# Delta-rule recurrence in a layer-1 block: by columns with two VectorE operations a step, decayed products on GpSimd, gate projections inside the first chunk

**Profiler page.** How to read it: one execution, slowest core, us unless ns; L and a number is a source line. 1 busy time by engine, 2 the same in 40 slices (tenths; PEclk the granted TensorE clock), 3 DMA queues, 4 the chain that set the end, 5 groups by cost and what they waited for, 6 DMA issues and landing times. The chain is left out here.

```text
span 1419.1 us, 18540 instructions; the slowest of 8 cores (1401.4 to 1419.1 us)
## 1 busy us (share of the span) xinstructions
PE 1216.1 (86%) x6692; PEld 799.7 (56%) x6723; DVE 1006.2 (71%) x1957; ACT 462.4 (33%) x718; POOL 515.8 (36%) x457
## 2 busy tenths in 40 slices
PE   4899989999999979997999999755777776898857
PEld 3475675675766757555666666423555453366612
DVE  3587685686696986569676667857898993677831
ACT  2131231232222232222222222225687792631011
POOL 2344343343444534324343334226544541051200
PEclk9899999999999989998999999988999997998979
DMA  8788988979657546313899946477888887985000
GB/s 231 222 219 204 256 241 210 244 238 279 172 162 195 141 117 213 104 45 104 256 281 276 275 143 194 105 234 267 278 270 264 288 284 266 346 247 197 1 5 4
DMA packets 186282, 286.54 MB, mean 202 GB/s; under 512 B 16264, under 2 KB 117256, under 8 KB 186064
## 3 DMA queue, kind: packets, MB, share of 16 engines
q1 hardware_dynamic: 171648, 256.76, 61.4%
q10 hardware_dynamic: 14544, 28.59, 6.9%
HBM read 219.62 MB, written 65.71 MB: 201 GB/s over the span
## 5 line engine op out<-in xcount | busy, mean ns | idle before, releaser
L337 PE MATMUL banks<-kv_w_hi,kv_ctxT_hi 128*128 128x512 f32 x808 | 341.5, 423 | 25.7 <-POOL kv_ctxT_lo L403 17.2
L337 PE MATMUL banks<-kv_w_hi,kv_ctxT_lo 128*128 128x512 f32 x808 | 322.3, 399 | 0.0
L337 PE MATMUL banks<-kv_w_lo,kv_ctxT_hi 128*128 128x512 f32 x808 | 321.8, 398 | 0.0
L418 POOL TENSOR_TENSOR kv_kn<-kv_kn,kv_ks 128x512 f32<-128x512 f32 (+1 forms) x101 | 106.1, 1051 | 383.3 <-DVE kv_kn L467 383.3
L337 PEld LDWEIGHTS banks<-kv_w_hi,kv_ctxT_hi 128*128 128x128 f32 x808 | 155.7, 193 | 90.7 <-issue 62.7
L396 ACT CAST kv_k<-kv_r 128x512 bf16<-128x512 f32 (+1 forms) x101 | 62.1, 615 | 382.5 <-DVE kv_r L475 382.5
L403 POOL TENSOR_TENSOR kv_ctxT_lo<-kv_ctxT,kv_ctxT_hi 128x512 fp32r<-128x512 f32 (+1 forms) x101 | 132.0, 1307 | 147.0 <-ACT kv_ctxT_hi L373 147.0
L337 PEld LDWEIGHTS banks<-kv_w_hi,kv_ctxT_lo 128*128 128x128 f32 x808 | 155.1, 192 | 36.3
L337 PEld LDWEIGHTS banks<-kv_w_lo,kv_ctxT_hi 128*128 128x128 f32 x808 | 156.1, 193 | 28.8 <-issue 1.0
L1672 POOL TENSOR_TENSOR ca_values<-ca_values,ca_v_scale_inv 128x1088 f32<-128x1088 f32 (+1 forms) x48 | 118.9, 2482 | 113.4 <-DMA ca_values<-v_d 103.2
L459 DVE TENSOR_TENSOR kv_kn<-banks,kv_bias 128x512 f32<-128x512 f32 (+1 forms) x101 | 69.3, 686 | 105.7 <-PE banks L337 105.4
(11 more groups left out here) (398 smaller groups left out, 1905.8 us busy)
## 6 DMA issues: line engine op xcount, KB each, us to landing
kv_ctxT<-ctxT SPq DMA_DIRECT2D x50, 512.0 KB, 9.9
v_d<-kv_values SPq DMA_DIRECT2D x25, 1024.0 KB, 8.3
kA_d<-kv_k SPq DMA_DIRECT2D x50, 512.0 KB, 8.0
common<-ctxT SPq DMA_DIRECT2D x24, 1024.0 KB, 16.3
common<-ctx ACTq DMA_DIRECT2D x48, 512.0 KB
common<-kA_d SPq DMA_DIRECT2D x45, 512.0 KB, 6.1
ca_values<-v_d SPq DMA_DIRECT2D x40, 544.0 KB, 5.6
kB_d<-kv_k SPq DMA_DIRECT2D x25, 512.0 KB, 10.1
```

The lines of the kernel that those rows point to most:

```text
L337: last = self.env.nc.tensor.matmul(bank, a[:, c, :], b[:, c, f], start=c == 0 and m == 0, stop=c == ND - 1 and m == 2)
L418: nc.gpsimd.tensor_tensor(heads, heads, repeat(self.ks[j % 2][0:n, 0, :].rearrange("p (h a) -> p h a", a=1), 2, HD), ALU.mult).then_inc(se ...
```

**Old kernel.**

| | us |
|---|---|
| median of 3 runs | 1428.73 |
| lowest and highest of them | 1418.80, 1433.49 |
| time of the profiled execution | 1420.82 |
| its span on the slowest core (core 4) | 1419.1 |
| spans of the 8 cores | 1401.4 to 1419.1 |
| busy over the span: PE, DVE, ACT, POOL | 1216.1, 1006.2, 462.4, 515.8 |

**Task.**

```python
def step(S, t):                       # ks = k * D ** -0.5
    q_t, k_t, v_t, a_t, b_t = t
    y = jnp.einsum('bhvk,bhk->bhv', S, k_t)
    err = y - v_t
    S = a_t[..., None] * S - (b_t[..., None] * err)[..., None] * k_t[:, :, None, :]
    o = jnp.einsum('bhvk,bhk->bhv', S, q_t)
    return (S, o)
...
a = jax.nn.sigmoid(x @ Wa + ba).reshape(b, t, H, D)
beta = jax.nn.sigmoid(x @ Wb + bb)
o = _delta_scan(q, k, v, a, beta)
mu = jnp.mean(o, axis=-1, keepdims=True)
var = jnp.mean(jnp.square(o - mu), axis=-1, keepdims=True)
o = (o - mu) * jax.lax.rsqrt(var + LN_EPS) * ln_g + ln_b
g = jax.nn.sigmoid(x @ Wg).reshape(b, t, H, D)
o = (o * g).reshape(b, t, H * D)
return o @ Wo
```

**Modification.** The recurrence goes by columns. For step r, one matmul brings column r of both products (of the later steps of the chunk, and of the outputs) to all partitions, ScalarE copies it to SBUF, and GpSimd multiplies it by the decay from r to each later step, except for the last column of each chunk and the first three of chunks two to four, which VectorE multiplies itself at the border between chunks. A step of VectorE is then one product of the whole column (keys and outputs interleaved, 32 x (16 - l) elements for the l-th step of a chunk) with the value of step r, and one addition into all later values and outputs of the chunk; the addition of one step is waited for by the product of the next. The table of decays is built by GpSimd from a, for which the units are now in the order a, k, q, v, g; the table of the last chunk is built in chunk two. The two gate units are projected, transposed and put through the sigmoid inside chunk one, so eight units come before the recurrence in place of nine or ten. The weights' ring, the places and the start times of the experts' loads change: two of the five places are loaded only once the last step's product is done. The layer norm's gain is folded into the matmul that spreads the deviations, and its separate multiplication goes away. Lines that only rename are left out below; the old loop over steps (L2393 to L2447) is replaced as a whole.

```diff
-    UNITS = [(m, s) for m in "vkqag" for s in range(2)]
+    UNITS = [(m, s) for m in "akqvg" for s in range(2)]
     FIRST, RING = 4, 6
+    SLOTS = (0, 1, 2, 3, 4, 5, 0, 1, 4, 5)
+    D_LAST = 6144
...
-        kq = before("kq").rearrange("p (i h t) -> p i h t", i=2, h=HH)
-        v, a, gate = sb("v", [P, HH, T]), sb("a", [P, HH, T]), sb("gate", [P, HH, T])
+        kq = before("kq").rearrange("p (i h t) -> p i h t", i=3, h=HH)
+        vo = sb("v_and_o", [P, HH, 2, T + 1])
...
+        def decay(eng, r):
+            n, l = divmod(r, L)
+            e_ = e_col(l)[:, :, :, 1:]
+            d_ = repeat(d_col(n, l).rearrange("p h (i t) -> p h i t", i=1)[:, :, :, 1:], 2, 2)
+            return eng.tensor_tensor(e_, e_, d_, ALU.mult)
...
+        GATE_AT = {3: 0, 8: 1}
+        GATE_T_AT = {6: 0, 11: 1}
         BUILT = 7
-        CONV = [u for u, (m, _) in enumerate(UNITS) if m in "qkv"]
+        BY_VECTOR = 3
+        def by_vector(r):
+            return r >= L and r % L < BY_VECTOR
+        def by_pool(r):
+            return sum(q_ % L < L - 1 and not by_vector(q_) for q_ in range(r + 1))
+        def blocks_at(t):
+            return [q_ for q_ in range(N_BLOCKS) if (q_ if q_ < NG else 2 * q_ - 2) == t]
...
+                sp.wait_ge(lin_full, MAIN)
+                next_weights.begin(sp, (1,))
+                sp.wait_ge(lin_full, len(UNITS))
                 sp.dma_start(wo[:], ins["L1_attn_Wo"].rearrange("(h p) n -> p h n", p=P)).then_inc(wo_loaded, 16)
-                sp.wait_ge(lin_full, len(UNITS))
-                next_weights.begin(sp, range(3))
                 sp.wait_ge(linT_full, len(UNITS))
                 sp.wait_ge(zb_ready, N_BLOCKS)
-                next_weights.begin(sp, (3, 4))
+                next_weights.begin(sp, (0, 4))
+                sp.wait_ge(e_used, T)
+                next_weights.begin(sp, (2, 3))
...
-                    pe.wait_ge(ks_ready, 2)
-                    pe.wait_ge(act_ready, len(CONV))
-                    pe.wait_ge(betaB_ready, 1)
+                    pe.wait_ge(kb_ready, 1)
+                    pe.wait_ge(act_ready, 4)
+                    pe.wait_ge(beta_in, 1)
                     for h in range(HH):
-                        for i in range(2):
-                            last = nc.tensor.matmul(by_step[i * C:(i + 1) * C, h, :], kq[:, i, h, :], kq[:, 0, h, :], start=True, stop=True)
+                        last = nc.tensor.matmul(by_step[:, h], kq[:, 0, h, :], kq[:, 1:3, h, :], start=True, stop=True)
                     last.then_inc(gh_full, 1)
...
+                def row(r):
+                    n, l = divmod(r, L)
+                    if r >= 2:
+                        pe.wait_ge(e_in, r - 1)
+                    at = n % 2 * L
+                    nc.tensor.matmul(row_ps[r % 2][:, 0:2 * HH * (L - l)].rearrange("p (h i t) -> p h i t", h=HH, i=2),
+                                     env.ident[0:C, r:r + 1].broadcast_to([C, P]), gh[0:C, :, :, at + l:at + L], start=True, stop=True).then_inc(row_full, 1)
...
+                for r in range(L):
+                    row(r)
                 for t in range(T):
                     n, l = divmod(t, L)
-                    row(t)
-                    if BLOCKS_FIRST <= t - BLOCKS_AT < N_BLOCKS:
-                        block_product(t - BLOCKS_AT)
-                    if n == 1 and l == 0:
-                        pe.wait_ge(linT_used, len(UNITS))
-                        pe.wait_ge(zb_in, N_BLOCKS)
                     if n and l == 0:
+                        if n == 1:
+                            pe.wait_ge(gate_used, len(GATE))
                         pe.wait_ge(c_done, n)
                         coefs_transposed([n - 1])
                         pe.wait_ge(cT_ready, 2 * n - 1)
                         pe.wait_ge(zb_ready, NG * len([b for b in BLOCKS if b[1] <= n]))
                         brought(n, [n - 1]).then_inc(z_full, 1)
+                    for q_ in blocks_at(t):
+                        block_product(q_)
+                    if t + L < T:
+                        row(t + L)
+                    if n == 0 and l in GATE_AT:
+                        i = GATE_AT[l]
+                        pe.wait_ge(*((conv_used, len(CONV)) if i == 0 else (lin_ready, MAIN + 1)))
+                        project(GATE[i], linT_ps[0])
+                    if n == 0 and l in GATE_T_AT:
+                        i = GATE_T_AT[l]
+                        if i:
+                            pe.wait_ge(gate_used, i)
+                        transposes(GATE[i], linT_ps[1])
...
+                def row_copied(r):
+                    l = r % L
+                    act.wait_ge(row_full, r + 1)
+                    if r >= L:
+                        act.wait_ge(e_used, r - L + 1)
+                    nc.scalar.copy(e_col(l).rearrange("p h i t -> p (h i t)"), row_ps[r % 2][:, 0:2 * HH * (L - l)]).then_inc(e_in, 1)
...
+                nc.gpsimd.memset(cf[:, :, :, L - 1:L], 1.0).then_inc(tails_ready, 1)
+                pool.wait_ge(a_ready, len(A))
+                pool.wait_ge(tails_ready, 1)
+                for s in range(L - 2, -1, -1):
+                    st(nc.gpsimd.tensor_tensor(cf[:, :, :, s], cf[:, :, :, s + 1], a_n[:, :, :, s + 1], ALU.mult))
+                pool.sem_inc(tails_ready, 1)
+                pool.wait_ge(lin_full, len(A) + 2)
+                for s in range(L):
+                    last = nc.gpsimd.memset(d_cols(s)[:, :, :, 0:1], 1.0)
+                st(last)
+                for s in range(L - 2, -1, -1):
+                    st(nc.gpsimd.tensor_tensor(d_cols(s)[:, :, :, 1:], d_cols(s + 1), repeat(a_n[:, 0:NCH - 1, :, s + 1:s + 2], 3, L - 1 - s), ALU.mult))
+                def whole_decay(n):
+                    nc.gpsimd.tensor_tensor(pa[:, :, of(n)], d_col(n, 0), repeat(a[:, :, n * L:n * L + 1], 2, L), ALU.mult).then_inc(pa_ready, 1)
...
+                def decayed(r):
+                    if r % L == L - 1 or by_vector(r):
+                        return
+                    pool.wait_ge(e_in, r + 1)
+                    decay(nc.gpsimd, r).then_inc(e_ready, 1)
+                for r in range(L):
+                    decayed(r)
+                whole_decay(1)
+                whole_decay(2)
...
+                        decayed(t + L)
+                    if n == 1:
+                        s = L - 1 - l
+                        if l == 0:
+                            pool.wait_ge(lin_full, MAIN)
+                            for s in range(L):
+                                last = nc.gpsimd.memset(d_col(NCH - 1, s)[:, :, 0:1], 1.0)
+                            st(last)
+                        else:
+                            st(nc.gpsimd.tensor_tensor(d_col(NCH - 1, s)[:, :, 1:], d_col(NCH - 1, s + 1), repeat(a[:, :, (NCH - 1) * L + s + 1:(NCH - 1) * L + s + 2], 2, L - 1 - s),
+                                                       ALU.mult))
+                        if s == 0:
+                            whole_decay(NCH - 1)
...
+                        nc.vector.scalar_tensor_tensor(kq[:, 1], kq[:, 0], -1.0, betaB[:], ALU.mult, ALU.mult).then_inc(kb_ready, 1)
                 dve.wait_ge(gh_full, 1)
-                nc.vector.tensor_tensor(gh[0:C], by_step[0:C], over_t(nbeta[:], T), ALU.mult).then_inc(gh_k_ready, 1)
+                dve.wait_ge(cleared, 1)
+                for half in range(2):
+                    lanes = slice(half * HALF, (half + 1) * HALF)
+                    if half:
+                        dve.wait_ge(gh_q_ready, 1)
+                    dst = gh[lanes, :, 0, :].rearrange("p h (n l) -> p h n l", l=L)[:, :, :, 0:L - 1]
+                    src = by_step[lanes, :, 0, half * HALF:(half + 1) * HALF].rearrange("p h (n l) -> p h n l", l=L)[:, :, :, 1:]
+                    nc.vector.tensor_copy(dst, src).then_inc(gh_k_ready, 1)
+                dve.wait_ge(act_ready, len(CONV))
+                v_ = vo[:, :, 0, 0:T]
...
-                for t in range(T):
-                    n, l = divmod(t, L)
...
+                def product(n, l):
+                    r = n * L + l
                     if l == L - 1:
+                        dve.wait_ge(e_in, r + 1)
+                    elif not by_vector(r):
+                        dve.wait_ge(e_ready, by_pool(r))
+                    u_ = repeat(repeat(vo[:, :, 0:1, r:r + 1], 2, 2), 3, L - l)
+                    t_ = tmp[:, 0:2 * HH * (L - l)].rearrange("p (h i t) -> p h i t", h=HH, i=2)
+                    nc.vector.tensor_tensor(t_, e_col(l), u_, ALU.mult).then_inc(e_used, 1)
+                    dve.wait_ge(e_used, r + 1)
+                    sums = vo[:, :, :, r + 1:(n + 1) * L + 1]
+                    return tick(nc.vector.tensor_tensor(sums, sums, t_, ALU.add))
+                dve.wait_ge(v_ready, 1)
+                dve.wait_ge(tails_ready, 2)
+                done = 0
+                for n in range(NCH):
+                    if n:
+                        for l in range(BY_VECTOR):
```

(69 more changed lines are left out.)

383 lines of the change are left out of this document (172 added, 211 removed).

**Estimate beforehand.** The prediction took VectorE's recurrence chain (98.5 us) to bound the stage; cut to 79 us, it gave -19, with +3 for a later start and -0.4 for the layer norm about -16.5 us: 1412 us, range 1402 to 1426.

**Effect.** The edit cost 2.0% of the run time.

The changed kernel took 1467.66 us as a median, against 1423.76 us for the kernel before in the same rounds. Two of the changed kernel's four executions in those rounds had one die at a lower clock and took 1481.41 and 1560.70 us, so the comparison goes by the others: the ratio is 1.020, with a 95% interval of 1.013 to 1.027. That is about 28 us slower (18 to 39 by the interval), where the forecast was 1412 us, some 16.5 us faster.

The account below looks back on a forecast made before the run.

Parts of the forecast that it names:

- the recurrence bounds the stage, and that its time goes straight to the end: Delta-rule stage: the recurrence, a VectorE chain of 98.5 us, is its only work; whatever is taken from it shortens the kernel.
- the two late loads of expert weights: Experts behind the recurrence: the two late loads should land before their experts come up; no cost in the sum.
- a VectorE operation costs 0.2 us plus 1.04 ns a column: Recurrence steps: two such operations a step over 4,352 columns a chunk, 15.5 us a chunk, 62 for four.
- 15.5 forecast: Each chunk's steps on VectorE: 32 x 0.20 + 2 x 4,352 x 1.04 ns = 15.5 us.
- a way to slower: GpSimd's strided products at twice the estimate: recurrence about 108 us, start slips 8, end near 1446; slower by over 1%: 0.09.
- 0.4 us plus 1.3 ns a column: Estimated cost of a GpSimd product in the recurrence, from 0.49 us at 64 columns and 0.73 at 256.
- the start slips by 3 us: Ahead of the first step: last SiLU comes later behind eight units, but gates no longer stand between; 3 us of loss.
- a border costs 5 us: Between chunks: coefficients' product 0.45, way through TensorE and ScalarE 3.3, four additions about 1.3; 5 us, 15 for three.
- 79 were forecast: Whole recurrence: 62 us for four chunks, 15 for three borders, 2 of stall for GpSimd's work in chunk two.
- the 19 us forecast for the recurrence: Gain claimed for the recurrence: 79 us in place of 98.5, 19 less.

**Why the prediction was wrong.**

**That the recurrence bounds the stage, and that its time goes straight to the end: right.** From its last step to the end the kernel is 1.4 us faster than before (18.4 and 41.4 us against 19.5 and 41.7), and the two late loads of expert weights cost nothing. The recurrence itself went from 98.4 to about 125 us, and the way to it from 59 to 69 us. That is all of the stage's loss of 35 us.

**That a VectorE operation costs 0.2 us plus 1.04 ns a column: right alone, wrong beside GpSimd.** In chunk four, where GpSimd has little to do, the 16 steps took 16.0 us against 15.5 forecast. In the first three they took 22.6, 23.9 and 20.2 us, and an operation over 480 columns up to 1.35 us in place of 0.66. Both operations of a step read two inputs from SBUF, and GpSimd's products read SBUF at the same time; in the old loop the two products with a row from PSUM, and the two sums, had at most one SBUF input. With GpSimd's new multiplications made over one head of 16 (the other 15 are then not decayed), the two operations fell from 74.6 to 61.0 us in all, the way to the first step from 68.9 to 61.6 us, and the stage from 253 to 243. I had a way to slower in which GpSimd's own products were too slow; they were not (0.77 us on average, where 0.4 us plus 1.3 ns a column gives about 0.7), it was what they did to VectorE. That path would have ended at 1446 us, and the kernel came near it, but by another way: that is chance.

**That the start slips by 3 us: mis-sized, it slipped by 10.** The additions of the convolution grew from 676 to 966 ns each (12.2 to 17.4 us for 18) while GpSimd built its tables, and the norm's own operation over 512 columns from 0.58 to 3.13 us while GpSimd cleared two tiles at the start of the stage. With both nearly undone, the rows over 128 partitions and GpSimd's multiplications over one head, the first step came after 58.0 to 59.2 us on six of eight cores, as before the change (63.7 on two), so the order of the units cost nothing that the runs show on these six.

**That a border costs 5 us: the step that failed most.** The three took 24.3, 9.3 and 8.9 us, 27.5 us more than forecast. I had counted TensorE's way through the border as it was, from idle, and had not summed what now stands in its queue ahead of it: 32 rows, nine blocks of products and two gate units between the first row and the first border. TensorE was busy without a break for 47 us there, 30 of them at 1.2 GHz, where the kernel before had 2.4 GHz in its first 17 us of steps, and VectorE waited 20.5 us for it.

**The main cause of the first border, and the largest single one of the loss, is that clock, and the clock goes with the new rows.** They contract over 64 partitions where the old ones took 128. With the rows over 128 partitions, same columns and same result, the granted clock was 1.00 from 4 us after the first step to chunk two, the first 16 rows took 11.4 to 12.9 us in place of 16, the first border 4 to 6 us in place of 23 or 24, and the stage 233 to 239 us in place of 253. Of these 16 us, 1.9 are no matter of the clock: the edit also put a pause between two of GpSimd's clears, and the norm's operation took 1.22 us in place of 3.13. In the kernel with GpSimd's multiplications over one head, the same edit gave 25 us; GpSimd's lighter work gave 10 us by itself and 19 on top of the rows. So the rows are the larger cause in either order. Filling TensorE's waits with other matmuls did not do it: the clock was at 1.00 when the rows began and fell to 0.50 some 10 us into them with no wait between. Nor did taking the gate units out of chunk one: the clock then stayed at 0.50 up to the border, where in the changed kernel it had come back right behind the first gate projection, and the border still took 21.7 us. The Trainium skill's page "TensorE: Matmul & The Clock Gate", section "Part 1: The HAM clock gate", says that the default state is throttled and activity releases the throttle. The trace agrees that the engine moves between 0.50 and 1.00, but here an engine that was busy in every microsecond stood at 0.50 for 30 us, and for over 40 us with the gate units out of chunk one; the measurement decides.

**What is left.** With the rows over 128 partitions and GpSimd's multiplications over one head, the recurrence took 97 to 100 us where 79 were forecast and 98.4 were needed before, and the stage 216 to 219 us on six cores and 222 on two: the loss is gone, but of the 19 us forecast for the recurrence hardly any is earned. Of the difference, 11 to 15 us are at the borders (26 to 30 us in place of 15, half of it at the first, where TensorE's queue is 33 us long even at the full clock) and 9 in the chunks (71 in place of 62, half of it in chunk two, where GpSimd masks blocks, clears and does a layer norm, and VectorE waits 2.7 us for the deviations). Which of GpSimd's remaining tasks costs how much was not taken apart; in chunks two and three the granted clock was 0.65 to 0.92 on average, so part of the clock's cost may still be in them. For the whole kernel's time none of these edits was shown to be faster than the changed kernel.

**What to carry to other kernels.**

Work moved to GpSimd isn't free when it reads SBUF: here VectorE's operations with two inputs from SBUF took up to twice their time while GpSimd worked beside them (1.35 us in place of 0.66), so price them that way, and leave one input in PSUM where that can be had. Before a step is called short, sum the whole queue of each engine between two points where all meet; a stage that had one limit (VectorE at 98 us) can turn into one with two limits that hide behind each other, so that curing one alone shows 10 or 16 us and both together 35. When a matmul gets a smaller contraction, look at the granted clock of the stretch and not only at its columns.

**What was not expected of the hardware.**

- With matmuls added ahead of the first row, TensorE's granted clock fell from 1.00 to 0.50 while it worked without a break, mostly on rows over 64 partitions of 32 to 512 columns. With the rows over 128 partitions it rose from 0.50 to 1.00 on all eight cores while TensorE worked on them, and stayed there to chunk two. A row of 512 columns (two matmuls) takes 2.07 us at 0.50 and 1.02 at 1.00.
- A VectorE operation on a 64x512 tile with two per-partition operands took 0.58 us before and 3.13 us with two GpSimd memsets beside it (0.94 and 1.83 us), as these rows of the changed kernel's timeline show; the last of them is the engine that had to wait for it:

```profile
1193.24 0.94 POOL L2381 MEMSET dr_products<- 64x1024 f32 x1
1193.25 3.13 DVE L176 TENSOR_SCALAR drn_nx<-x_own,drn_mv,drn_std 64x512 f32<-64x512 f32 x1
1194.13 1.83 POOL L2382 MEMSET dr_v_and_o<- 128x2080 f32 x1
...
1196.43 0.69 PE L193 MATMUL banks<-ident,drn_nx 64*128 64x64 f32 x4 [7.01 <-DVE drn_nx L176]
```

- The Trainium skill's page "SBUF — State Buffer", section "Who interferes with whom", says that whichever of the two engines comes first keeps the shared pair of ports for the whole instruction when VectorE runs in a mode with two ports, and that a TENSOR_SCALAR can enter such a mode. The trace agrees: 3.13 us is about the two memsets, 2.77 us, and the rest of the operation. Two more kernels fit. With GpSimd's multiplications over one head a third memset, of 0.94 us, followed right behind the two, and the operation took 3.88 us. With the rows over 128 partitions GpSimd paused behind the first memset, and it took 1.22 or 1.23 us, 0.28 of them after that memset's end, as the rows below show. In which mode the operation ran, no trace shows.

```profile
1232.77 0.95 POOL L2382 MEMSET dr_products<- 128x1024 f32 x1
1232.77 1.23 DVE L176 TENSOR_SCALAR drn_nx<-x_own,drn_mv,drn_std 64x512 f32<-64x512 f32 x1
1233.78 0.31 POOL L2383 MEMSET dr_products<- 128x32 f32 x1
```
